# A decoder with short contexts: the mask moved into keys and values, exponentials read from PSUM, two row strips of TensorE

## What was changed

It concerns the decoder for up to 128 keys.

- Scores: a head uses 32 rows of queries and keys (two heads' channels; the other head's half of the queries is zero), and two quads, in two different strips of 32 rows, are issued in turn into two banks. GpSimd no longer spreads queries; ScalarE writes them twice, scaled by a column that is -1/4 or 0 by the parity of the head.
- Mask: the keys have the first key subtracted and the invalid ones are set to zero, so that an invalid key scores 0 against the first key's 0; the rows of V and the column of ones that sums the probabilities are zero for invalid keys.
- VectorE takes the minimum of each quad in one reduction of the bank, and writes no scores; ScalarE takes the exponentials from the bank.
- `av` fills one bank for all 16 heads of a batch, and VectorE divides all 16 at once; `k` and `ctx` fill one bank where they filled two.
- Banks: scores 4 (were 2), the rings 2 and 2 (were 3 and 3). The list of the order is written out.

```diff
+    if SHORT_KEYS:
+        order = Order(SHORT_ORDER, "R", fills | {"ctx": 1, "s": 2})
+        counts = (2, 2, 4)
+    else:
+        order = Order(decoder_order(NQ, QUADS, CHUNKS, HF), "R", fills | {"ctx": DC, "s": 1})
+        counts = (3, 3, 2)
...
+                    elif name == "s" and SHORT_KEYS:
...
+                        two = [scores.fill() for n in range(2)]
+                        pe.wait_ge(scores.moved, two[1][1])
+                        for i in range(4):
+                            for n, (bank, empty) in enumerate(two):
+                                last = nc.tensor.matmul(bank[0:S, i * KEYS:(i + 1) * KEYS], q_of[strip(j, n), i % 2, i // 2, b * S:(b + 1) * S],
+                                                        kT[strip(j, n), b % 2, i // 2, :], start=True, stop=True)
...
+                    elif name == "pt" and SHORT_KEYS:
+                        pe.wait_ge(scores.moved, exps_of(j, g))
+                        turn(to_act, [probs[:, j % 4, i, :] for i in range(4)], S)
+                    elif name == "av" and SHORT_KEYS:
+                        later = max(f"v{j}", f"pt{4 * j + 3}", key=lambda part: done(to_act, part, 0))
+                        pe.wait_ge(to_act.moved, done(to_act, later, g))
+                        bank, empty = to_dve.fill()
+                        pe.wait_ge(to_dve.moved, empty)
+                        for quad in range(QUADS):
+                            for i in range(4):
+                                head = head_at(quad, i)
+                                last = nc.tensor.matmul(bank[0:S, head * (HD + 1):(head + 1) * (HD + 1)], probsT[:, j % 2, quad, i, :],
+                                                        v_rows[:, j % 2, 0, head, :], start=True, stop=True)
...
+                    elif name == "q" and SHORT_KEYS:
+                        bank, filled = to_act.drain()
+                        act.wait_ge(to_act.full, filled)
+                        nc.scalar.activation(q_of[:, 0, j, :], all_tokens(bank), ACT.Copy, scale=weights.of_parity[:, 0:1])
+                        nc.scalar.activation(q_of[:, 1, j, :], all_tokens(bank), ACT.Copy, scale=weights.of_parity[:, 1:2]).then_inc(to_act.moved, 1)
...
+                    elif name == "e" and SHORT_KEYS:
+                        bank, filled = scores.drain()
+                        act.wait_ge(least_ready, g * NQ + (j + 1))
+                        act.wait_ge(scores.full, filled)
+                        for i in range(4):
+                            last = nc.scalar.activation(probs[:, j % 4, i, :], bank[0:S, i * KEYS:(i + 1) * KEYS], ACT.Exp, scale=-1.0,
+                                                        bias=least[:, 4 * j + i:4 * j + i + 1])
+                        last.then_inc(scores.moved, 1)
...
+                        for e in range(DC):
+                            last = stt(kT[:, j % 2, e, :], bank[:, e * KEYS:(e + 1) * KEYS], bank[:, e * KEYS:e * KEYS + 1], valid[:, j % 2, :],
+                                       ALU.subtract, ALU.mult)
...
+                    elif name == "s" and SHORT_KEYS:
+                        for n in (2 * j, 2 * j + 1):
+                            dve.wait_ge(scores.full, g * NQ + (NQ + n + 1))
+                            hold(dve)
+                            nc.vector.tensor_reduce(least[:, 4 * n:4 * n + 4], scores.banks[n % 4][0:S, :].rearrange("s (h k) -> s h k", h=4),
+                                                    AX.X, ALU.min).then_inc(least_ready, 1)
+                    elif name == "av" and SHORT_KEYS:
...
+                        step_t.done(dve, nc.vector.reciprocal(inverse, heads[:, :, HD]))
+                        tt(cat[:, j % 2, :].rearrange("s (h e) -> s h e", h=HEADS), heads[:, :, 0:HD],
+                           inverse.unsqueeze(2).to_broadcast([S, HEADS, HD]), ALU.mult).then_inc(to_dve.moved, 1)
```

More of the change, by code:

```diff
@@ L1124, in __init__ @@
         self.of_head = take(heads_of_chunk)
+        self.of_parity = take(2)
         self.lin_bias = take(D)
@@ L1149, in change_block @@
     held, stored = su.sem("held"), su.sem("stored")
[L1150 removed]
+    norm_step = Steps(su.sem("norm_step"), 8 + 2 * (HB + HB))
     rows = {n: su.sbuf(f"{n}_rows", [P, DC, D]) for n in ("Wk", "Wv", "Wr", "Wcr")}
@@ L1355, in decoder_order @@
     return [name for slot in slots for name in slot] + tail
+SHORT_ORDER = (
[14 rows of a table added]
+).split()
 def decoder_block(nc, ctx, signals, ins, ident, weights, x3, out, label, KEYS, CHUNKS, chosen):
@@ L1374, in decoder_block @@
     NONE_YET = -1.0e38
+    SHORT_KEYS = label == "short"
     space = Space(nc, ctx, label, signals)
@@ L1420, in decoder_block @@
     amax, power, scale, inv_scale = (sb(n, [S, 1, NBLK]) for n in ("amax", "power", "scale", "inv_scale"))
-    order = Order(decoder_order(NQ, QUADS, CHUNKS, HF), "R",
-                  {"xaT": 1, "kvr": 1, "xbT": 1, "kc": 1, "gate": 1, "x4T": 1, "q": 1, "ctx": DC, "v": 1, "pt": 1, "catT": 1, "xqT": 1,
-                   "wr": 1, "vc": 1, "k": 1, "av": 1, "wo": 1, "lin": 1, "s": 1})
+    fills = {"xaT": 1, "kvr": 1, "xbT": 1, "kc": 1, "gate": 1, "x4T": 1, "q": 1, "v": 1, "pt": 1, "catT": 1, "xqT": 1,
+             "wr": 1, "vc": 1, "k": 1, "av": 1, "wo": 1, "lin": 1}
@@ L1425, in decoder_block @@
+    if SHORT_KEYS:
+        order = Order(SHORT_ORDER, "R", fills | {"ctx": 1, "s": 2})
+        counts = (2, 2, 4)
+    else:
+        order = Order(decoder_order(NQ, QUADS, CHUNKS, HF), "R", fills | {"ctx": DC, "s": 1})
+        counts = (3, 3, 2)
     banks = [ctx.enter_context(nc.psum_tensor(f"{label}_bank{i}", [P, BANK], F32)) for i in range(8)]
-    to_act = Ring(banks[0:3], sem("to_act_full"), sem("to_act_moved"),
+    to_act = Ring(banks[0:counts[0]], sem("to_act_full"), sem("to_act_moved"),
@@ L1427, in decoder_block @@
                   fills_of(order, ("xaT", "kvr", "xbT", "kc", "gate", "x4T", "q", "ctx", "v", "pt", "catT", "xqT")))
-    to_dve = Ring(banks[3:6], sem("to_dve_full"), sem("to_dve_moved"), fills_of(order, ("wr", "vc", "k", "av", "wo", "lin")))
-    scores = Ring(banks[6:8], sem("scores_full"), sem("scores_moved"), fills_of(order, ("s",)))
+    to_dve = Ring(banks[counts[0]:counts[0] + counts[1]], sem("to_dve_full"), sem("to_dve_moved"),
+                  fills_of(order, ("wr", "vc", "k", "av", "wo", "lin")))
@@ L1431, in done, with strip, head_at, exps_of @@
+    scores = Ring(banks[8 - counts[2]:8], sem("scores_full"), sem("scores_moved"), fills_of(order, ("s",)))
+    least_ready, valid_ready = sem("least_ready"), sem("valid_ready")
+    def strip(j, n):
+        at = 2 * (j % 2) + n
+        return slice(2 * HD * at, 2 * HD * (at + 1))
+    def head_at(quad, i):
+        return i // 2 * HP + 2 * quad + i % 2
+    def exps_of(n, g):
+        return scores.after(g + 1, f"s{n // 2}", 1 - n % 2)
     def done(ring, part, g):
         return in_place(order, ring, part, g)
+    def filled_by(ring, part, g):
+        return done(ring, part, g) - ring.per - len(ring.banks)
@@ new lines, in one_before, with two_before @@
+    def one_before(engine, ring, part_of, j, g):
+        if j >= 1:
+            engine.wait_ge(ring.full, filled_by(ring, part_of(j - 1), g))
+        elif not (isinstance(g, int) and g == 0):
+            engine.wait_ge(ring.full, filled_by(ring, part_of(G - 1), g - 1))
+    def two_before(engine, ring, part_of, j, g):
+        if j >= 2:
+            engine.wait_ge(ring.full, filled_by(ring, part_of(j - 2), g))
+        elif not (isinstance(g, int) and g == 0):
+            engine.wait_ge(ring.full, filled_by(ring, part_of(j + 2), g - 1))
@@ L1447, in decoder_block @@
     x5_read, x5_biased, xq_ready = sem("x5_read"), sem("x5_biased"), sem("xq_ready")
-    step_act, step_r, step_t = Steps(sem("step_act"), 2), Steps(sem("step_r"), 33), Steps(sem("step_t"), 74)
+    EARLY_K = sum(f"R.k{b}" in order.names for b in range(G))
+    step_act = Steps(sem("step_act"), 2)
+    step_r = Steps(sem("step_r"), 31 + EARLY_K if SHORT_KEYS else 33)
+    step_t = Steps(sem("step_t"), 56 + G - EARLY_K if SHORT_KEYS else 74)
     def hold(engine):
@@ L1551, in program @@
                         pe.wait_ge(ctx_loaded[j % 2], g * (16 * 2) + 16 * (j // 2 + 1))
-                        for c in range(DC):
-                            turn(to_act, [ctx_rows[:, j % 2, t, c * P:(c + 1) * P] for t in range(CHUNKS)], ROWS)
+                        if SHORT_KEYS:
+                            turn(to_act, [ctx_rows[:, j % 2, 0, c * P:(c + 1) * P] for c in range(DC)], ROWS)
+                        else:
+                            for c in range(DC):
+                                turn(to_act, [ctx_rows[:, j % 2, t, c * P:(c + 1) * P] for t in range(CHUNKS)], ROWS)
+                    elif name == "k" and SHORT_KEYS:
+                        pe.wait_ge(x_loaded, 16 * (3 * DC + 1))
+                        pe.wait_ge(to_act.moved, done(to_act, f"ctx{j}", g))
+                        bank, empty = to_dve.fill()
```

(102 more changed lines are left out.)

23 lines of the change are left out of this document (17 added, 6 removed), and 14 rows, old and new, of the table SHORT_ORDER.

## The program it belongs to

```python
def _L1_xattn_ref(queries, keys, values, valid_lens, Wq, Wk, Wv, Wo):
    q = jnp.einsum('bsd,hde->bhse', queries, Wq)
    k = jnp.einsum('bsd,hde->bhse', keys, Wk)
    v = jnp.einsum('bsd,hde->bhse', values, Wv)
    scores = jnp.einsum('bhqe,bhke->bhqk', q, k) / math.sqrt(HD)
    pos = jnp.arange(1, kv_len + 1, dtype=jnp.int32)
    mask = pos[None, :] > valid_lens[:, None]
    scores = jnp.where(mask[:, None, None, :], jnp.float32(-1000000.0), scores)
    attn = jax.nn.softmax(scores, axis=-1)
    out = jnp.einsum('bhqk,bhke->bhqe', attn, v)
    out = out.transpose(0, 2, 1, 3).reshape(queries.shape[0], queries.shape[1], H * HD)
    return out @ Wo
```

## The kernel as it stood

| | |
|---|---|
| median of 3 runs | 3371.5 us (3367.89 to 3380.3) |
| profiled execution | 3364.99 us, its span 3361.3 us |
| mean granted TensorE clock | 0.876 |
| PE, PEld busy | 2685.0 us (80%), 2207.4 us (66%) |
| DVE busy | 1877.5 us (56%) |
| ACT busy | 1247.5 us (37%) |
| POOL busy | 496.0 us (15%) |

### Profiler output for the unedited kernel

One profiled execution on the slowest core, in us unless ns is written; L12 is line 12 of the kernel. 1 busy time (PEld: TensorE's weight loads), 2 busy tenths in 40 slices (PEclk: granted clock), 3 DMA queues, 4 the chain that ended last, 5 costly groups with the idle time before them and its releaser, 6 DMA issues. The chain is left out here.

```text
span 3361.3 us, 50377 instructions
## 1 busy us (share of the span) xinstructions
PE 2685.0 (80%) x14958; PEld 2207.4 (66%) x14958; DVE 1877.5 (56%) x4897; ACT 1247.5 (37%) x2861; POOL 496.0 (15%) x339
## 2 busy tenths in 40 slices
PE   6889888689999999999999526676767676767685
PEld 4666665478888888888888413555555565655564
DVE  1223333356566666666566642757575858575745
ACT  2223322254444444444444122434343434343432
POOL 0100001111111111111111002121212121212120
PEclk9999998889999999999999867787878787879786
DMA  5222321013322223332322330000000000000000
GB/s 134 60 59 59 81 63 49 26 45 81 89 70 70 70 80 81 81 80 78 92 70 72 90 65 9 5 14 5 13 5 13 5 13 5 13 5 13 5 8 7
DMA packets 170890, 158.23 MB, mean 47 GB/s; under 512 B 32866, under 2 KB 164460, under 8 KB 170764
## 3 DMA queue, kind: packets, MB, share of 16 engines
q1 hardware_dynamic: 166668, 153.29, 17.2%
q10 hardware_dynamic: 4096, 3.67, 0.4%
HBM read 82.44 MB, written 7.34 MB: 27 GB/s over the span
## 5 line engine op out<-in xcount | busy, mean ns | idle before, releaser
L899 PE MATMUL experts_bank<-experts_w,experts_slotsT 128*128 128x256 f32 x2048 | 479.1, 379 | 0.5 <-DMA experts_bias<-in_L_ffn_b 0.5
L899 PEld LDWEIGHTS experts_bank<-experts_w,experts_slotsT 128*128 128x128 f32 x2048 | 382.4, 190 | 52.2 <-DMA experts_bias<-in_L_ffn_b 0.9
L1043 DVE SCALAR_TENSOR_TENSOR mixed<-mixed,experts_rescale,experts_bank 112x257 f32<-112x257 f32 x512 | 234.4, 475 | 228.0 <-PE experts_bank L909 227.8
L909 PE MATMUL experts_bank<-experts_y,experts_combineT 128*112 128x257 f32 x1024 | 285.3, 384 | 4.7 <-DMA experts_y<-experts_y_mixed 3.9
L868 PE MATMUL experts_bank<-experts_phi,x2T 128*112 128x128 f32 x2048 | 250.9, 277 | 44.5 <-DMA experts_phi<-in_L_ffn_phi 30.4
L1707 ACT ACTIVATE short_probs<-short_probs,short_least 112x128 f32<-112x128 f32 x512 | 163.0, 389 | 304.2 <-DVE short_least L1854 304.2
L868 PEld LDWEIGHTS experts_bank<-experts_phi,x2T 128*112 128x112 f32 x2048 | 241.1, 181 | 52.6 <-issue 33.3
L1058 POOL TENSOR_TENSOR experts_dispatch<-experts_dispatch,experts_factors 112x1024 f32<-112x1024 f32 x48 | 112.0, 2361 | 1027.6 <-DVE experts_factors L1017 1027.6
L879 PE MATMUL experts_bank<-experts_dispatch,X 112*128 112x128 f32 x2048 | 260.1, 278 | 3.9 <-POOL experts_dispatch L1058 3.9
L879 PEld LDWEIGHTS experts_bank<-experts_dispatch,X 112*128 112x128 f32 x2048 | 255.0, 194 | 11.5 <-POOL experts_dispatch L1058 4.2
L1034 DVE TENSOR_TENSOR experts_y_mixed<-experts_bank,experts_bias 128x512 f32<-128x512 f32 x256 | 176.2, 688 | 112.8 <-PE experts_bank L899 99.5
(11 more groups left out here) (305 smaller groups left out, 4723.6 us busy)
## 6 DMA issues: line engine op xcount, KB each, us to landing
experts_y<-experts_y_mixed SPq DMA_DIRECT2D x1024, 64.0 KB, 2.0
experts_w<-in_L_ffn_W SPq DMA_DIRECT2D x16, 1024.0 KB, 5.5
attn_key_scale<-in_x SPq DMA_DIRECT2D x32, 448.0 KB, 8.8
attn_ctx_rows<-in_ctx SPq DMA_DIRECT2D x8, 1500.0 KB
experts_bias<-in_L_ffn_b SPq DMA_DIRECT2D x16, 512.0 KB, 6.2
attn_bias<-in_fside_BxSxS SPq DMA_DIRECT2D x8, 656.2 KB, 19.0
short_ctx_rows<-in_ctx SPq DMA_DIRECT2D x32, 128.0 KB, 2.0
attn_x_in<-in_x SPq DMA_DIRECT2D x8, 448.0 KB, 10.6
```

Source lines behind the costliest of these rows:

```text
L899: last = nc.tensor.matmul(bank[:, i * D:(i + 1) * D], slotsT[:, k, (2 * pair + i) % HELD, n, :], w[:, n, k, :], start=(k == 0), stop=(k == ...
L909: nc.tensor.matmul(outs.banks[j % 2][0:S, 0:D + 1], combineT[:, j, :], y[:, Y_HOME[j // 8], j % 8, :], start=True, stop=True).then_inc(out ...
L1043: nc.vector.scalar_tensor_tensor(sums, sums, rescale[:, j:j + 1], outs.banks[j % 2][0:S, 0:D + 1], ALU.mult, ALU.add).then_inc(outs.moved, 1)
```

## A guess before measuring

No decoder engine was taken as full: TensorE works some three quarters of the time, then waits in order for others. 3371.5 - 40 - 50 - 45 + 25 = 3261 us, set at 3255 for shorter rounding waits; range 3180 to 3335.

## Measured

Change in run time: +1.1%.

The changed kernel took 3409.97 us (median of 4 runs, 3405.35 to 3413.54), the kernel before 3372.74 us beside it. The ratio is 1.0108 (95% interval 1.0084 to 1.0132): 37 us slower, where 116 us faster was forecast.

A forecast was written before the change was run, and what follows sets the result against it.

The forecast's parts named there:

- 50 us gained at the product: Decoder, `av` once per batch instead of four times: 50 of TensorE's 92.2 us wait for transposed probabilities comes back.
- 25 us for ScalarE's extra work and the smaller rings: Decoder: 25 us lost to queries written twice, a scaled column of ones (about 15 us) and two-bank rings.
- The prediction's way to a slower kernel: Two-bank rings: TensorE waits 0.54 us at most of 450 fills, some 220 us, ending near 3455 us; slower by over 0.5%: 0.08.
- Scores: 40 us: Decoder scores: strips side by side halve TensorE's 133 us; 40 us counted, as TensorE does not always set the pace.
- The 66 us: Decoder scores: half of TensorE's 133 us for 128 quads at 1.04 us each goes if two strips run together.
- the edge of its range: Whole kernel: upper edge 3335 us, where the rings or the granted clock take most of the freed time.
- VectorE: 45 us: Decoder: of about 120 us freed on VectorE, much of it ahead of the four-bit rounding, 45 us counted as gain.
- 120 us estimated: VectorE's freed work: masks and minima from 156 to 77 us, divisions and GpSimd's absence some 40 us more.
- 0.6 us estimated: VectorE's minima: one reduction of 512 columns, twice the 286 ns of 128 columns; 128 of them make 77 us.
- 85 us: Decoder: the scores' 40 us and VectorE's 45 us of forecast gain taken together.

## Afterwards

### Why the prediction was wrong

**The main cause.** The change is three changes. The new scores, mask and exponentials alone make the kernel 2.12% faster, 71 us: with the other two undone it took 3304.84 us, against 3376.26 us for the kernel before beside it. The other two cost 108 us together and turn that into 37 us slower. One is the product with the values, done once per batch for 16 heads: put back to four products of 4 heads, the changed kernel took 3336.23 us, 80 us less; done alone in the kernel before, it cost 54 us. The other is the bank that each of the two rings gave up so that the scores could have four: with the banks as before, and keys and context again filling two each, the changed kernel took 3361.07 us, 58 us less. Rings of two alone cost the kernel before 71 us, at a wait behind the context's move that the changed kernel does not have. (The differences are those of the ratios to the kernel before, which ran beside each variant; singly undone the two add up to 138 us, so some 30 us of them overlap.)

**The step that failed: 50 us gained at the product.** The forecast was that with one product per batch most of TensorE's 92.2 us of waiting ahead of it comes back. The wait did go, to 9.3 us. But it was not what set the pace. Two engines that walk one list wait at the next common point instead: the product done alone in the kernel before made VectorE's wait for it grow from 57.3 to 114.8 us and TensorE's wait for the rounding from 123.0 to 142.0, and 61.6 us for the recurrence's last product appeared. A turn of the changed kernel shows the hand-over, in its timeline:

```profile
2520.62 0.53 ACT L1750 ACTIVATE short_probsT<-short_bank 128x448 f32<-128x448 f32 x1
...
2521.97 1.95 PE L1569 MATMUL short_bank<-ident,short_work 128*112 128x128 f32 x8 [7.50 <-DVE short_work L1960]
...
2529.17 0.63 PE L1569 MATMUL short_bank<-ident,short_xs 112*128 112x112 f32 x2 [4.50 <-DVE short_xs L2079]
...
2531.13 6.15 PE L1675 MATMUL short_bank<-short_v_rows,short_probsT 128*112 128x17 f32 x32 [1.33 <-ACT short_probsT L1750]
...
2537.32 0.26 DVE L2032 RECIPROCAL short_inv_sums<-short_bank 112x16 f32<-112x16 f32 x1 [5.33 <-PE short_bank L1675]
```

TensorE stands 7.50 and 4.50 us for VectorE. The transposed probabilities of two of the batch's four quads are moved before these stalls, and those of the third by 2521.15 us (first line), ahead of the second stall. Then TensorE does all 16 heads in one go, and VectorE stands 5.33 us. In four parts, up to three of them could already be done. That grouping costs time is shown by two runs; that this hand-over is how is read from the timeline. A later place does not help: with two of the blocks, and the transposes behind them, a few steps later in the order the kernel took 3438.27 us, 31 us more, while VectorE's wait for the product fell only from 203.4 to 181.5 us. An earlier place was not tried.

**The term that was mis-sized: 25 us for ScalarE's extra work and the smaller rings.** ScalarE's extra work was there: its two writes of the queries take 20.1 us where one took 8.7, the column of ones 10.6, the values 15.3 for 11.7. But its busy time did not grow (1247.5 and 1246.1 us), as the exponentials took 17.7 us less (163.0 to 145.3). The rings cost more than the whole term: 58 us in the changed kernel, net of what four score banks save there, and 71 us when done alone in the kernel before. The prediction's way to a slower kernel was that TensorE waits out a move of 0.54 us at most of the 450 fills that ScalarE empties, up to 220 us. The waits that came are fewer and longer: in the changed kernel 16 of up to 3.5 us behind the values' move and 14 of up to 2.2 us at the recurrence, in the kernel before with rings of two 8 of up to 10.6 us. The rings cost a quarter to a third of the 220 us, and did not make the kernel slower by themselves: with the small rings kept and the product put back it was 1.3% faster than before.

**Scores: 40 us, and the clock.** Half of the scores' time was to go, 66 us: 74 us went (158.3 to 84.3). The 66 us come from one quad of 1.04 us, which ran at the full clock; all 128 quads took 165 us and not 133. But this did not make TensorE's work shorter. In the best variant, with product and banks as before, the scores save 52 us over seven turns (135.7 to 83.3), and TensorE is still busy 793.7 us where it was 790.0: its other matmuls take all of it back, at equal or nearly equal counts. The transposes of the probabilities take 80.9 us where they took 72.7, the product 130.8 for 116.9, the output projection 35.3 for 29.3, the values 34.5 for 28.8. In every kernel with the new scores the granted clock over the seven turns is 0.72 to 0.76, without them 0.78 or 0.79; that this lower clock is what stretches the others, and why it is lower, no run shows by itself. The prediction had the clock only as a reason for the edge of its range.

**VectorE: 45 us.** The work freed was judged well: 120 us estimated, 135 measured, with a reduction of 112x512 at 683 ns (0.6 us estimated). How much of it counts can't be told apart from the scores' part; together the two were put at 85 us, and what is left of the change without its two costly parts is 71 us. That the sum comes near is partly luck: the forecast had 40 of the 85 us come from shorter work of TensorE, and in the run the gain is all in its idle time, 287.9 us over seven turns where it was 344.8.

### What to carry to other kernels

When engines walk one common order, a wait that a regrouping removes is worth nothing until the next common wait has been looked at; work in small parts can fill those waits, and here one large block with the same work did not. The price of a PSUM bank taken from a ring can be estimated in the old kernel, in one edit, before the new code is built, but it is the price at the old kernel's fills: here 71 us there and 58 in the new one, at other waits. A group of matmuls that gets shorter has saved TensorE time only when the engine's busy time as a whole is shorter too. And where a change bundles several parts, each done alone tells more than the sum of their busy times.

### What the runs showed of the hardware

**A lower clock doubles the block.** The windows view of the changed kernel in one turn (stretch, length, busy us and records of PE, PEld, DVE, ACT and POOL, granted clock, DMA share, GB/s):

```profile
2514.50:2521.90 7.40, 0.00 (x0) 0.00 (x0) 6.35 (x13) 3.32 (x7) 0.73 (x1) 0.50 0.00 0
2521.90:2531.10 9.20, 3.33 (x14) 2.65 (x14) 8.01 (x20) 2.08 (x8) 2.34 (x1) 0.50 0.00 1
2531.10:2537.30 6.20, 6.17 (x33) 6.18 (x34) 0.89 (x3) 0.15 (x1) 0.00 (x0) 0.50 0.00 0
2555.00:2564.50 9.50, 8.25 (x24) 4.25 (x25) 0.00 (x0) 4.94 (x11) 6.90 (x7) 1.00 0.00 0
2564.70:2568.00 3.30, 3.30 (x36) 3.30 (x35) 0.01 (x1) 0.79 (x2) 1.01 (x2) 1.00 0.00 0
```

Behind 7.4 us with no matmul and 9.2 us with 3.33 us of them the granted clock is 0.50 (1.2 GHz), and the product of 16 heads takes 6.15 us; behind a stretch that was busy 8.25 of 9.5 us it is 1.00 (2.4 GHz), and the same 32 records take 3.23 us. So the stall was paid twice here: as idle time, and again in the block behind it, at the low clock. The Trainium skill, "TensorE: Matmul & The Clock Gate", section "What's actually happening", has two states of the clock that depend on how busy TensorE has been; the trace agrees, with 0.50 and 1.00.

**Strips run together, but want banks.** Sixteen records of two strips, two quads of scores, took 1.13 us in the changed kernel where eight of full height, one quad, took 1.04 us in the kernel before, both at a granted clock of 1.00. The Trainium skill, "TensorEngine Tiling (Array Packing)", section "Restrictions and Gotchas", says that different row tiles write to different PSUM banks and that row tiling so adds to the pressure on PSUM. The runs agree and put a price on it here: putting the scores back from four banks to two and the rings from two to three made the changed kernel 58 us faster, although the scores then wait 51.1 us for the exponentials.
